# Two of the four channel folds of a gated cross-attention and expert kernel: added within SBUF by DMA instead of by GpSimd

## The chip, the cores and the metric

The kernel runs on one core of a Trainium2 chip, in one launch. The metric is the device time of an execution in microseconds; each figure given is the median of the runs. The five engines of the core run their own instruction streams and meet only at semaphores: TensorE (PE, with its weight loads shown as PEld), VectorE (DVE), ScalarE (ACT), GpSimd (POOL) and SyncE (SP). Transfers run on 16 DMA engines, which serve the requests of all queues.

## The reference, cut to what matters

Everything is float32. `x` and the context are 8 x 128 x 256. A long convolution with gating comes first, then a mixture of eight experts of which two are used for each row:

```python
x = x + tanh(g_xattn[0]) * xattn(ctx, ctx, layernorm(x), ssm_kernel, D, 8)
x = x + tanh(g_ffn[0]) * ffn(layernorm(x), router_w, router_b, expert_w, expert_b, out_w, out_b)

def xattn(k, v, q, ssm_kernel, D, head_dim):     # 16 heads of 8 channels, L = 256
    kv = einsum('bhil,bhjl->bijhl', k_, v_)      # every pair of channels i, j of a head
    y = irfft(rfft(kv, 2L) * rfft(ssm_kernel, 2L))[..., :L]      # causal convolution along l
    out = einsum('bijhl,bhil->bjhl', y + kv * D, q_)             # sum over the 8 channels i
    return out

def ffn(x, ...):
    gates = normalised two largest of softmax(x @ router_w + router_b)
    expert_out = gelu(x @ expert_w[e] + expert_b[e])  for all 8 experts e
    return (sum over e of gates[e] * expert_out[e]) @ out_w + out_b
```

The place of the change is the sum over the eight channels i in the second line of `xattn`'s end.

## The kernel before, in words

The eight batch rows are two groups of four (`G = 2`, `BG = 4`). For each group and head, a product of context channels is formed (`products`, on POOL or DVE), convolved by TensorE with a Toeplitz matrix (`convolve`, 32 of them), and multiplied by the queries on DVE (`query_products`). The results lie in the tile `zq`: for each group eight slots, one for each channel i, each 128 partitions x 1024 float32 (4 KB a partition, 512 KB in all). The semaphore `read_out` counts the finished `query_products`.

`sum_channels(b)` (line 798) then adds the slots of one batch row on TensorE: each slot is transposed into the same PSUM bank, which accumulates (line 819). For the first group that is 8 slots by 2 halves, so 16 transposes a row. For the second group some slots have been added beforehand: `FOLDS` names pairs (source slot, target slot), and `fold` (line 411) adds slot 4 into 0 and 6 into 2 on POOL, 5 into 1 and 7 into 3 on DVE. So 4 slots are left, 8 transposes a row. PE waits in `sum_channels` for both engines' counts, `dve_folded` and `pool_folded` (lines 812 and 814).

After the convolutions, TensorE runs the experts: `experts(n, b, k)` makes one 128 x 512 result of six matmuls (lines 878 to 880: high and low parts of a split float32 in two halves), 32 blocks in all, ACT applies the gelu (line 633), DVE weights and accumulates (line 1165). Nothing is scheduled by a planner: each engine's program is written out by hand, in order. Around the change the orders are:

- POOL: `relative(3)`, `relative(4)`, `weights_low(3)` (line 402), the two folds, `relative(5)`, `relative(6)` (lines 395 and 396: prepare expert weights), `weights_low(4..6)`, `relative(7)`, two bias additions, `weights_low(7)`, `scales(3)` and the other bias additions.
- DVE: the last `query_products`, `z_low(2)`, `z_low(3)`, its two folds, then the router's choice (`choose_values` from line 1109, `choose_experts`, `weigh`) and the accumulations.
- PE: `experts(0..4)` with the router's logits between, then `sum_channels(4)` and `(5)`, `experts(5)`, `sum_channels(6)`, `experts(6)`, `sum_channels(7)`, and on with the experts.
- SP: the expert weights are loaded one expert at a time, 256 KB each, through four raw buffers (`raw_weights`, line 307). The last one, expert 7, waits for `weights_low(3)`, the instruction that stands ahead of POOL's folds.

POOL issues no DMA in this kernel.

Of the kernel before, what the change touches and what calls it, by code (L numbers as in the profile page):

```python
# [30 lines left out]
ALU = mybir.AluOpType  # L31
# [12 lines left out]

RELATIVE_BY_DVE, LOW_BY_DVE = (), (1,)
FOLDED_BY_DVE = ((), (1, 3))
FOLDED_BY_POOL = ((), (0, 2))
FOLDS = ((4, 0), (5, 1), (6, 2), (7, 3), (2, 0), (3, 1), (1, 0))
WARM_UP = (12, 1, 6, 1, 5, 1)
EARLY = 2  # L50
# [3 lines left out]
def flamingo_kernel(nc, x, ctx_in, g_xattn, g_ffn, ssm_kernel, ssm_d, router_w, router_b, expert_w, expert_b,  # L54
                    out_w, out_b, out):
    B, S, L = x.shape
    H = ssm_kernel.shape[0]
# [14 lines left out]
    with ExitStack() as stack:  # L72
# [3 lines left out]
        def sem(name):  # L76
            return stack.enter_context(nc.semaphore(name))
# [55 lines left out]
        zq = zq_t[:, :].rearrange("p (g i n a) -> p g i n a", g=G, i=HD, n=P)  # L133
# [57 lines left out]
        identity_ready = sem("identity_ready")  # L191
        twice_ready = sem("twice_ready")
        pool_products_ready = sem("pool_products_ready")
        pool_folded = sem("pool_folded")
        inverse_std_ready = sem("inverse_std_ready")
        variances_ready = sem("variances_ready")
        late_query_scales_ready = sem("late_query_scales_ready")
# [39 lines left out]
        dve_folded = sem("dve_folded")  # L237
# [6 lines left out]
        read_out = sem("read_out")  # L244
# [145 lines left out]
        def relative(eng, e, done):  # L390

            eng.wait_ge(last_rows_in, 16 if e < EARLY else 32)
            eng.wait_ge(bias_in[e], 16)
            r = e % RAW
            eng.tensor_tensor(raw[:, r, 0, :], raw[:, r, 0, :], wlast[:, e, :], ALU.subtract)
            eng.tensor_tensor(raw[0:P - 1, r, 1, :], raw[0:P - 1, r, 1, :], wlast[0:P - 1, e, :],
                              ALU.subtract).then_inc(done, 1)

        def weights_low(eng, e, done):

            eng.wait_ge(weights_high_ready, e + 1)
            eng.tensor_tensor(w_lo[:, :, e, :], raw[:, e % RAW], w_hi[:, :, e, :].bitcast(F32),  # L402
                              ALU.subtract).then_inc(done, 1)

        def folded(eng, g, i):

            for engine, done in ((FOLDED_BY_DVE, dve_folded), (FOLDED_BY_POOL, pool_folded)):
                if i in engine[g]:
                    eng.wait_ge(done, sum(len(f) for f in engine[:g]) + engine[g].index(i) + 1)

        def fold(eng, g, i, done):

            eng.wait_ge(read_out, (g + 1) * H)
            for j, (_, into) in enumerate(FOLDS[:i]):
                if into in FOLDS[i] or FOLDS[j][0] in FOLDS[i]:
                    folded(eng, g, j)
            src, dst = FOLDS[i]
            terms = zq[:, g].rearrange("p i n a -> p i (n a)")
            eng.tensor_tensor(terms[:, dst], terms[:, dst], terms[:, src], ALU.add).then_inc(done, 1)  # L419

        @block.gpsimd
        def _(pool):
# [88 lines left out]
            relative(pool, 3, weights_relative)  # L511
            relative(pool, 4, weights_relative)
            weights_low(pool, 3, weights_low_ready)
            fold(pool, 1, 0, pool_folded)
            fold(pool, 1, 2, pool_folded)
            relative(pool, 5, weights_relative)
            relative(pool, 6, weights_relative)
            for n in range(4, 7):
# [214 lines left out]
        def _(pe):  # L733
# [47 lines left out]
            def convolve(n):  # L781

                g, h = divmod(n, H)
                for i, (first, _) in enumerate(TOEP):
                    if n == first:
                        pe.wait_ge(toeplitz_in[i], 16)
                if by_vector(n):
                    pe.wait_ge(dve_products_ready, BY_VECTOR.index(n) + 1)
                else:
                    pe.wait_ge(pool_products_ready, n + 1 - sum(by_vector(m) for m in range(n)))  # L790
                ring_free(n)
                y = ring[n % RING][:, 0:NP * CB].rearrange("p (n a) -> p n a", a=CB)
                src = kv[:, n % SLOTS, 0:NP]
                within, past = toep[:, h, P:2 * P], toep[:, h, 0:P]
                pe.matmul(y, within, src, start=True, stop=False)  # L795
                pe.matmul(y[:, :, BG:CB], past, src[:, :, 0:BG], start=False, stop=True).then_inc(convolved, 1)  # L796

            def sum_channels(b):

                g = b // BG  # L800

                if b % BG == 0:
                    pe.wait_ge(read_out, (g + 1) * H)

                if b >= 2:
                    pe.wait_ge(x1_ready, b - 1)
                if b == BG:
                    pe.wait_ge(logits_evacuated, 1)
                if b == BG + 1:
                    pe.wait_ge(indices_ready, 1)  # L810
                if FOLDED_BY_DVE[g]:
                    pe.wait_ge(dve_folded, sum(len(i) for i in FOLDED_BY_DVE[:g + 1]))
                if FOLDED_BY_POOL[g]:
                    pe.wait_ge(pool_folded, sum(len(i) for i in FOLDED_BY_POOL[:g + 1]))
                gone = [FOLDS[i][0] for i in FOLDED_BY_DVE[g] + FOLDED_BY_POOL[g]]
                slots = [i for i in range(HD) if i not in gone]
                for c in range(C):
                    for i in slots:
                        last = pe.matmul(red[b % 2][:, P * c:P * (c + 1)], zq[:, g, i, :, BG * c + b % BG], ident[:, :],  # L819
                                         is_transpose=True, start=(i == 0), stop=(i == slots[-1]))  # L820
                last.then_inc(summed, 1)
# [116 lines left out]
            convolve(16)  # L938
            convolve(17)
            sum_channels(0)  # L940
            sum_channels(1)
            for n in range(18, 22):
                convolve(n)
            sum_channels(2)
            sum_channels(3)
            for n in range(22, 29):
# [65 lines left out]
        def _(dve):  # L1012
# [67 lines left out]
            def z_low(b):  # L1080

                dve.wait_ge(z_high_ready, b + 1)
                dve.tensor_tensor(zT_lo[:, b].rearrange("p c n -> p (c n)"), zbanks[b][:, 0:L],
                                  zT_hi[:, b].rearrange("p c n -> p (c n)").bitcast(F32),
                                  ALU.subtract).then_inc(z_low_ready, 1)
# [19 lines left out]
            def choose_values(g):  # L1105

                dve.wait_ge(logit_rows_ready, g + 1)
                for b in range(BG):
                    dve.max(topv[:, b, :], lgv[:, b, :]).then_inc(tops_ready, 1)
                dve.wait_ge(tops_ready, BG * (g + 1))  # L1110
                dve.tensor_copy(tops, topv).then_inc(tops_copied, 1)
                dve.wait_ge(tops_copied, g + 1)
                if g:
                    dve.wait_ge(gap_tanh_ready, g)
                dve.tensor_tensor(gap[:, :], topv[:, :, 0], tops[:, :, 1], ALU.subtract).then_inc(gap_ready, 1)
# [98 lines left out]
            query_products(31)  # L1214
            z_low(2)
            z_low(3)
            fold(dve, 1, 1, dve_folded)
            fold(dve, 1, 3, dve_folded)
            choose_values(0)
            choose_experts(0)  # L1220
            weigh(0)
# [82 lines left out]
```

## Time and profile before

| | |
|---|---|
| median of 3 runs | 113.68 us (113.64, 113.68, 114.54) |
| span of the profiled execution, first to last instruction | 112.1 us |
| PE, DVE, ACT, POOL busy | 104.3, 89.6, 57.7, 61.8 us |
| DMA moved | 10.00 MB |

The profiled execution's own time is listed as its span alone; the median of the timed runs is 1.6 us above it, which is what lies around the span. Times in the rows count from the span's start. A matmul's shown duration includes its passage through the pipeline, so the distance between starts, and not the duration, tells how fast TensorE goes on.

### The profile page before, as it was taken

To read this page: it belongs to the slowest core of one execution; us is meant where nothing else is said; L and a number is where in the kernel's file an instruction comes from. 1 tells how busy PE (TensorE), PEld (TensorE's weight loads), DVE (VectorE), ACT (ScalarE), POOL (GpSimd) and SP (SyncE) were. 2 spreads that over 40 slices of the span, in tenths; PEclk is the share of its full clock that TensorE was granted. 3 is DMA by queue.
4 is the path that set the end of the run, shared out by engine and by line. 5 is a ranking of instruction groups with operands and counts; after the bars stand their busy time and mean duration, and the time that the engine had idled before them with its cause. 6 is when DMAs were issued, how large, how long until landed. Compare 5 with 4: busy or idle time off the path is not lost.

```text
span 112.1 us, 1945 instructions
## 1 busy us (share of the span) xinstructions
PE 104.3 (93%) x586; PEld 89.4 (80%) x586; DVE 89.6 (80%) x295; ACT 57.7 (51%) x145; POOL 61.8 (55%) x82
## 2 busy tenths in 40 slices
PE   4946999999999999999999999999999999999970
PEld 4936988788989977867788888887788888888960
DVE  0166699999999999999999979688189987767860
ACT  4051749265418095674469697965444352442510
POOL 4015798999999959999999999900000000000000
PEclk9996799999999999999999999999999999999999
DMA  2845999557837451003000000000000111010122
GB/s 68 266 153 168 264 369 337 175 146 213 249 114 223 137 152 49 0 3 94 0 6 0 0 0 0 0 0 0 0 0 6 47 47 27 19 50 11 36 60 80
DMA packets 11091, 10.00 MB, mean 89 GB/s; under 512 B 1314, under 2 KB 11082, under 8 KB 11082
## 3 DMA queue, kind: packets, MB, share of 16 engines
q1 hardware_dynamic: 9570, 8.78, 26.5%
q10 hardware_dynamic: 1512, 1.12, 3.3%
q8 instruction: 4, 0.07, 0.3%
q14 instruction: 5, 0.04, 0.1%
HBM read 8.82 MB, written 1.07 MB: 88 GB/s over the span
## 4 chain that ended last, share of the span: by engine, by line
PE 50%; DVE 22%; POOL 12%; DMA 7%; issue 5%; ACT 1%; SPq 1%; DVEq 0%; POOLq 0%
PE ring L878 11%; PE ring L880 11%; PE ring L879 11%; DVE zq_t L1065 6%; POOL zq_t L419 5%; DVE zq_t L1067 5%; DMA ctx_t<-in_ctx 4%; PE red L819 3%; DVE kv_t L387 3%; DMA dcol<-in_L_xattn_D 2%; DVE zq_t L1070 2%; DVE zq_t L1069 2%; PE red L745 2%; PE zbank L922 2%; POOL kv_t L387 2%
## 5 line engine op out<-in xcount | busy, mean ns | idle before, releaser
L1165 DVE SCALAR_TENSOR_TENSOR mix_t<-ring,ctxT_t,mix_t 128x256 f32<-128x256 f32 x53 | 25.4, 482 | 6.0 <-ACT ring L633 4.3
L633 ACT ACTIVATE ring<-ring 128x512 f32<-128x512 f32 (+1 forms) x32 | 18.1, 567 | 18.6 <-PE ring L880 18.5
L387 POOL TENSOR_TENSOR kv_t<-ctxT_t 128x320 f32<-128x320 f32 x25 | 21.5, 886 | 8.4 <-ACT ctxT_t L545 6.0
L878 PE MATMUL ring<-w_hi_t,zT_hi_t 128*128 128x512 f32 (+1 forms) x64 | 25.5, 399 | 0.0
L880 PE MATMUL ring<-w_hi_t,zT_lo_t 128*128 128x512 f32 (+1 forms) x64 | 24.6, 384 | 0.0
L879 PE MATMUL ring<-w_lo_t,zT_hi_t 128*128 128x512 f32 (+1 forms) x64 | 24.6, 384 | 0.0
L795 PE MATMUL ring<-kv_t,toep_t 128*128 128x288 f32 x64 | 21.4, 416 | 0.0
L796 PEld LDWEIGHTS ring<-kv_t,toep_t 128*128 128x128 f32 x64 | 12.2, 190 | 3.4
L880 PEld LDWEIGHTS ring<-w_hi_t,zT_lo_t 128*128 128x128 f32 x64 | 12.0, 188 | 2.5
L878 PEld LDWEIGHTS ring<-w_hi_t,zT_hi_t 128*128 128x128 f32 x64 | 12.0, 188 | 2.2
L879 PEld LDWEIGHTS ring<-w_lo_t,zT_hi_t 128*128 128x128 f32 x64 | 12.1, 189 | 1.9
L1065 DVE TENSOR_TENSOR zq_t<-ring,qT_t 128x256 f32<-128x256 f32 x32 | 13.1, 408 | 0.1
L796 PE MATMUL ring<-kv_t,toep_t 128*128 128x144 f32 x64 | 13.1, 286 | 0.0
L819 PEld LDWEIGHTS red<-ident,zq_t 128*128 128x128 f32 x96 | 11.3, 193 | 0.8 <-issue 0.6
L819 PE MATMUL red<-ident,zq_t 128*128 128x128 f32 x96 | 11.6, 276 | 0.2 <-POOL zq_t L419 0.2
L1067 DVE TENSOR_TENSOR zq_t<-ring,qT_t 128x192 f32<-128x192 f32 x32 | 10.9, 342 | 0.0
L795 PEld LDWEIGHTS ring<-kv_t,toep_t 128*128 128x128 f32 x64 | 9.8, 190 | 0.6 <-issue 0.2
L402 POOL TENSOR_TENSOR w_lo_t<-ctx_t,w_hi_t 128x512 fp32r<-128x512 f32 x7 | 9.2, 1325 | 0.0
L739 PE MATMUL ring<-ident 128*128 128x128 f32 x25 | 5.8, 387 | 1.6 <-POOL ident L475 1.6
L556 ACT ACTIVATE qT_t<-x_t 128x256 f32<-128x256 f32 x8 | 3.3, 412 | 7.0 <-DVE x_t L1078 7.0
L419 POOL TENSOR_TENSOR zq_t<-zq_t 128x1024 f32<-128x1024 f32 x2 | 6.7, 3380 | 0.0
L745 PE MATMUL red<-ident,ctx_t 128*128 128x128 f32 x16 | 4.1, 410 | 2.5 <-DMA ctx_t<-in_ctx 2.5
(139 smaller groups left out, 182.4 us busy)
## 6 DMA issues: line engine op xcount, KB each, us to landing
ctx_t<-in_L_ffn_expert_w SPq DMA_DIRECT2D x8, 256.0 KB, 4.3
toep_t<-kpad_dram SPq DMA_DIRECT2D x3, 512.0 KB, 6.7
x_t<-in_x SPq DMA_DIRECT2D x8, 128.0 KB
out<-x_t SPq DMA_DIRECT2D x7, 128.0 KB
wlast_t<-in_L_ffn_expert_w SPq DMA_DIRECT2D x1, 768.0 KB, 6.3
ctx_t<-in_ctx ACTq DMA_DIRECT2D x2, 256.0 KB, 3.1
zq_t<-in_x ACTq DMA_DIRECT2D x2, 256.0 KB, 4.6
ctx_t<-in_ctx SPq DMA_DIRECT2D x2, 256.0 KB, 4.7
```

The source lines that it names most:

```text
L387: eng.tensor_tensor(dst, head.unsqueeze(1).to_broadcast([P, HB + 1, HD * CB]), windows(ctxT_t, g, h, HB + 1), ALU.mult).then_inc(done, 1)
L419: eng.tensor_tensor(terms[:, dst], terms[:, dst], terms[:, src], ALU.add).then_inc(done, 1)
L633: act.activation(y, y, ACT.Gelu_apprx_tanh).then_inc(gelu_ready, 1)
L795: pe.matmul(y, within, src, start=True, stop=False)
L796: pe.matmul(y[:, :, BG:CB], past, src[:, :, 0:BG], start=False, stop=True).then_inc(convolved, 1)
L819: last = pe.matmul(red[b % 2][:, P * c:P * (c + 1)], zq[:, g, i, :, BG * c + b % BG], ident[:, :], is_transpose=True, start=(i == 0), stop ...
L878: pe.matmul(y, hi, whi, start=(c == 0), stop=False)
L879: pe.matmul(y, hi, wlo, start=False, stop=False)
L880: last = pe.matmul(y, lo, whi, start=False, stop=(c == C - 1))
L1065: dve.tensor_tensor(terms(HB * P, [[P * CB, HB]], H, HD), pairs, windows(qT_t, g, h, HB).rearrange("p d (i a) -> p d i a", i=HD), ALU.mult)
L1067: dve.tensor_tensor(terms(H, [[(P + H) * CB, HB - 1]], H, HD), pairs[:, 1:HB], q[:, 0:HD].unsqueeze(1).to_broadcast([P, HB - 1, HD, CB]), ...
L1165: dve.scalar_tensor_tensor(out=acc, in0=block_bank(n)[:, L * e:L * (e + 1)], scalar=gate, in1=acc, op0=ALU.mult, op1=ALU.add).then_inc(mix ...
```

## The change

The two folds that POOL added with its own instructions are issued by POOL as two DMAs from SBUF to SBUF that add to their destination (`accum_op`). Each moves 128 x 1024 float32. Each has a semaphore of its own, for which `sum_channels` waits in place of `pool_folded`. The two DVE folds are the same, and so is every other instruction. The helper `fold` loses its generality (waits among folds, of which none applied).

```diff
-FOLDED_BY_POOL = ((), (0, 2))
+FOLDED_BY_DMA = ((), (0, 2))
...
-        def fold(eng, g, i, done):
-
-            eng.wait_ge(read_out, (g + 1) * H)
-            for j, (_, into) in enumerate(FOLDS[:i]):
-                if into in FOLDS[i] or FOLDS[j][0] in FOLDS[i]:
-                    folded(eng, g, j)
+        def landed(g, i):
+
+            return folds_landed[sum(len(f) for f in FOLDED_BY_DMA[:g]) + FOLDED_BY_DMA[g].index(i)]
+
+        def slots_of(g, i):
+
+            terms = zq[:, g].rearrange("p i n a -> p i (n a)")
             src, dst = FOLDS[i]
-            terms = zq[:, g].rearrange("p i n a -> p i (n a)")
-            eng.tensor_tensor(terms[:, dst], terms[:, dst], terms[:, src], ALU.add).then_inc(done, 1)
+            return terms[:, dst], terms[:, src]
+
+        def fold(dve, g, i):
+
+            dve.wait_ge(read_out, (g + 1) * H)
+            into, other = slots_of(g, i)
+            dve.tensor_tensor(into, into, other, ALU.add).then_inc(dve_folded, 1)
+
+        def fold_on_the_way(pool, g, i):
+
+            pool.wait_ge(read_out, (g + 1) * H)
+            into, other = slots_of(g, i)
+            pool.dma_start(into, other, accum_op=ALU.add).then_inc(landed(g, i), 16)
...
-            fold(pool, 1, 0, pool_folded)
-            fold(pool, 1, 2, pool_folded)
+            fold_on_the_way(pool, 1, 0)
+            fold_on_the_way(pool, 1, 2)
...
-                if FOLDED_BY_POOL[g]:
-                    pe.wait_ge(pool_folded, sum(len(i) for i in FOLDED_BY_POOL[:g + 1]))
-                gone = [FOLDS[i][0] for i in FOLDED_BY_DVE[g] + FOLDED_BY_POOL[g]]
+                for i in FOLDED_BY_DMA[g]:
+                    pe.wait_ge(landed(g, i), 16)
+                gone = [FOLDS[i][0] for i in FOLDED_BY_DVE[g] + FOLDED_BY_DMA[g]]
```

On POOL's stream, between `weights_low(3)` (`w_lo_t`) and `relative(5)` (`ctx_t`, which also waits for that expert's bias), this changes:

```order
 L402 TENSOR_TENSOR w_lo_t<-ctx_t,w_hi_t 128x2x256 [waits weights_high_ready]
-L419 TENSOR_TENSOR zq_t<-zq_t 128x1024 [waits read_out] x2
+L425 DMA zq_t<-zq_t 128x1024 [waits read_out] x2
 L395 TENSOR_TENSOR ctx_t<-ctx_t,wlast_t 128x256 [waits bias_in5,last_rows_in]
 L396 TENSOR_TENSOR ctx_t<-ctx_t,wlast_t 127x256
```

The two additions are gone and two DMA issues stand in the same place; nothing was moved past them.

On PE's stream, `experts(4)` (into `obank`) and `sum_channels(4)` and `(5)` (`zq_t`) stood so before:

```order
L880 MATMUL obank<-w_hi_t,zT_lo_t 128x512
L819 MATMUL red<-ident,zq_t 128x128 [waits dve_folded,logits_evacuated,pool_folded,x1_ready,read_out]
L819 MATMUL red<-ident,zq_t 128x128 x7
L819 MATMUL red<-ident,zq_t 128x128 [waits dve_folded,pool_folded,indices_ready,x1_ready]
L819 MATMUL red<-ident,zq_t 128x128 x7
L878 MATMUL ring<-w_hi_t,zT_hi_t 128x512 [waits mixed_in]
```

and now, with the line numbers six higher:

```order
L825 MATMUL red<-ident,zq_t 128x128 [waits dve_folded,fold_landed0,logits_evacuated,fold_landed1,x1_ready,read_out]
L825 MATMUL red<-ident,zq_t 128x128 x7
L825 MATMUL red<-ident,zq_t 128x128 [waits fold_landed0,dve_folded,fold_landed1,indices_ready,x1_ready]
L825 MATMUL red<-ident,zq_t 128x128 x7
```

The first transpose of `sum_channels(4)` waits for both landings, and all later PE work is queued behind it.

## Rows read from the trace of the kernel before

**Rows 1.** The page: span, and busy time, share and instructions of each engine.

```profile
span 112.1 us, 1945 instructions
PE 104.3 (93%) x586; PEld 89.4 (80%) x586; DVE 89.6 (80%) x295; ACT 57.7 (51%) x145; POOL 61.8 (55%) x82
```

**Rows 2.** Windows: length, busy by PE, PEld, DVE, ACT, POOL; clock, DMA share, GB/s.

```profile
56.00:64.00 8.00, 7.78 (x51) 6.93 (x51) 7.65 (x19) 6.55 (x19) 8.00 (x10) 1.00 0.01 2
64.00:72.00 8.00, 8.00 (x39) 6.65 (x38) 6.03 (x14) 6.72 (x16) 7.75 (x12) 1.00 0.00 0
72.00:90.00 18.00, 18.00 (x94) 14.68 (x93) 13.88 (x48) 8.72 (x21) 1.09 (x2) 1.00 0.03 8
90.00:107.00 17.00, 16.99 (x100) 14.76 (x98) 12.99 (x31) 7.33 (x15) 0.00 (x0) 1.00 0.11 31
```

**Rows 3.** The chain of waits, 48 to 59 us: start, length, what.

```profile
49.51 2.79 POOL zq_t L419
...
52.87 3.38 POOL zq_t L419
56.24 0.14 issue
56.38 2.04 PE red L819 x16
```

**Rows 4.** Timeline of PE around the sums of channels: start, duration, operation.

```profile
55.77 0.39 PE L880 MATMUL obank<-w_hi_t,zT_lo_t 128*128 128x512 f32 x1
56.38 2.04 PE L819 MATMUL red<-ident,zq_t 128*128 128x128 f32 x16 [0.22 <-POOL zq_t L419]
...
59.40 0.40 PE L880 MATMUL ring<-w_hi_t,zT_lo_t 128*128 128x512 f32 x1
59.64 1.05 PE L819 MATMUL red<-ident,zq_t 128*128 128x128 f32 x8
```

**Rows 5.** Timeline of DVE, then POOL: the four folds one by one.

```profile
49.45 1.21 DVE L419 TENSOR_TENSOR zq_t<-zq_t 128x1024 f32<-128x1024 f32 x1
...
50.58 3.40 DVE L419 TENSOR_TENSOR zq_t<-zq_t 128x1024 f32<-128x1024 f32 x1
...
49.51 3.39 POOL L419 TENSOR_TENSOR zq_t<-zq_t 128x1024 f32<-128x1024 f32 x1
...
52.87 3.37 POOL L419 TENSOR_TENSOR zq_t<-zq_t 128x1024 f32<-128x1024 f32 x1
```

**Rows 6.** Timeline of POOL, then of ACT, behind the folds.

```profile
56.20 0.72 POOL L395 TENSOR_TENSOR ctx_t<-ctx_t,wlast_t 128x256 f32<-128x256 f32 x1
...
57.65 0.63 ACT L579 ACTIVATE w_hi_t<-ctx_t 128x512 fp32r<-128x512 f32 x1 [0.87 <-POOL ctx_t L396]
```

**Rows 7.** Expert 7's load: SP's issue; size and time from issue to landing.

```profile
49.63 0.37 SPq L307 DMA_DIRECT2D ctx_t<-in_L_ffn_expert_w  x1
...
ctx_t<-in_L_ffn_expert_w SPq DMA_DIRECT2D x1, 256.0 KB, 2.7
```

**Rows 8.** Windows: that load alone on the DMA engines; and one full microsecond earlier.

```profile
50.50:52.00 1.50, 1.50 (x8) 1.09 (x6) 1.50 (x2) 0.64 (x2) 1.50 (x1) 1.00 0.62 175
15.00:16.00 1.00, 1.00 (x7) 0.84 (x6) 1.00 (x6) 0.18 (x1) 1.00 (x3) 1.00 1.09 387
```

**Rows 9.** Source rows: SP's slowest repeated issue; then groups by line: POOL and DVE alike.

```profile
L369 SPq DMA_DIRECT2D out<-x_t x7: 603/604/660, 86.3 to 107.6; - x7
...
L402 POOL TENSOR_TENSOR w_lo_t<-ctx_t,w_hi_t 128x512 fp32r<-128x512 f32 x7 | 9.2, 1325 | 0.0
...
L402 DVE TENSOR_TENSOR w_lo_t<-ctx_t,w_hi_t 128x512 fp32r<-128x512 f32 x1 | 0.9, 860 | 0.0
```

**Rows 10.** Timeline of PE, and windows before and after: an idle stretch and the clock.

```profile
9.31 1.12 PE L745 MATMUL red<-ident,ctx_t 128*128 128x128 f32 x4 [2.45 <-DMA ctx_t<-in_ctx]
...
6.85:9.31 2.46, 0.01 (x2) 0.01 (x1) 2.28 (x9) 1.52 (x6) 1.18 (x2) 1.00 0.64 211
9.31:12.60 3.29, 3.29 (x16) 3.29 (x17) 2.37 (x7) 1.07 (x3) 1.53 (x2) 0.50 0.70 192
```

More of the change, by code:

```diff
@@ L193, in flamingo_kernel @@
         pool_products_ready = sem("pool_products_ready")
-        pool_folded = sem("pool_folded")
+        folds_landed = [sem(f"fold_landed{i}") for i in range(sum(len(f) for f in FOLDED_BY_DMA))]
         inverse_std_ready = sem("inverse_std_ready")
@@ L403, in weights_low @@
                               ALU.subtract).then_inc(done, 1)
[L405 to L409, printed above, removed]
-        def fold(eng, g, i, done):
-            eng.wait_ge(read_out, (g + 1) * H)
-            for j, (_, into) in enumerate(FOLDS[:i]):
-                if into in FOLDS[i] or FOLDS[j][0] in FOLDS[i]:
-                    folded(eng, g, j)
-            src, dst = FOLDS[i]
-            terms = zq[:, g].rearrange("p i n a -> p i (n a)")
-            eng.tensor_tensor(terms[:, dst], terms[:, dst], terms[:, src], ALU.add).then_inc(done, 1)
+        def landed(g, i):
+            return folds_landed[sum(len(f) for f in FOLDED_BY_DMA[:g]) + FOLDED_BY_DMA[g].index(i)]
+        def slots_of(g, i):
+            terms = zq[:, g].rearrange("p i n a -> p i (n a)")
+            src, dst = FOLDS[i]
+            return terms[:, dst], terms[:, src]
[7 more added lines that the diff above has]
+            pool.dma_start(into, other, accum_op=ALU.add).then_inc(landed(g, i), 16)
         @block.gpsimd
@@ L1216, in _ @@
             z_low(3)
-            fold(dve, 1, 1, dve_folded)
-            fold(dve, 1, 3, dve_folded)
+            fold(dve, 1, 1)
+            fold(dve, 1, 3)
             choose_values(0)
```

## The prediction, made before the changed kernel was run

> **What bounds the kernel now.** I read the page first: PE is busy 104.3 of 112.1 us, more than any other engine [rows 1]. The windows by stage say where that holds: from 64 to 107 us PE is busy all the time at full clock, while DVE, ACT and POOL have room, and the DMA engines are nearly idle [rows 2]. Between 56 and 64 us PE lacks 0.22 us. The chain of waits shows why: it runs through POOL's two folds, which follow each other from 49.51 to 56.24 us, and enters PE at `sum_channels(4)` at 56.38 us [rows 3]. So POOL's second fold is what PE waits for, and nothing behind it makes PE wait until the last microseconds.
>
> How long does PE wait there? The timeline gives it by the distance of starts. Where nothing holds PE up, the transposes begin 0.24 us behind the last matmul (59.40 to 59.64). Ahead of `sum_channels(4)` it is 0.61 us (55.77 to 56.38) [rows 4]. **The folds cost PE 0.37 us now**, and without any wait the transposes would begin at 56.01 us. This is all that the change can take away. And since PE goes on without a break from there, each microsecond by which the folds come later than 56.01 us lengthens the kernel by as much.
>
> **The change part by part.** *POOL's two additions go* (2 x 3.38 us). What follows on POOL begins at 56.20 us now and may begin some 4 us earlier; ACT, which waits 0.87 us for one of these results, gains that [rows 6]. I cost both at nothing: the work of PE covers them, and it does not wait for ACT or POOL in these stages [rows 2].
>
> *DVE's folds become shorter.* One by one, the four folds take turns: DVE's first needs 1.21 us, its second, begun at 50.58, ends only at 53.98; POOL's first needs 3.39 us though it began beside DVE's [rows 5]. An order that explains the four rows is DVE 1.2, POOL 2.2, DVE 1.1, POOL 2.3 us, one holding up the other. Without POOL's additions DVE ends its folds at about 51.9 us instead of 54.0. Worth nothing at the end either: PE's wait ends with the last fold of the four, and the router's choice behind them on DVE feeds accumulations for which PE does not wait here.
>
> *Two DMAs come in.* POOL is free for them at 49.51 us, as it is now. Their landing is the sum that decides, and this trace holds no DMA issued by POOL and none that adds. So I bound each part.
>
> - Issue. Lower bound: SP's issue of the expert load, 0.37 us [rows 7]. Upper bound: as long as POOL's whole addition, 3.38 us. I take 1.0 us: SP's slowest repeated issue is 0.66 us, and for the same subtraction POOL takes 1325 ns where DVE takes 860, a factor of 1.54 [rows 9].
> - From the issue's end to the first data: expert 7's load was issued from 49.63 to 50.00 us, and its data begin with the window at 50.50, so 0.5 us [rows 7, 8]. First data of fold 0: 49.51 + 1.0 + 0.5 = 51.0 us. The second issue ends at 51.5 us, while the first fold still moves, so it costs nothing more.
> - The expert load itself: 256 KB take 0.62 of 1.50 us, so 0.93 us of all 16 engines [rows 8]. It is issued at the same moment as the folds, and about 0.6 us of it will be left at 51.0.
> - Movement. Two folds are 2 x 512 KB = 1.05 MB to be written. By the expert load's row, a pass over that much takes 4 x 0.93 = 3.7 us; by the best full microsecond, 387 GB/s at a share of 1.09, so 355 GB/s for a share of 1, it takes 2.95 us [rows 8]. A copy reads each byte once. A fold must bring in the old value of its target as well, two reads for each write, so I double: **5.9 us** by the better row, 7.4 by the other. I take 5.9, since the folds' runs of 4 KB a partition are longer than those of either row.
> - Tail: the expert load's data are over by 52.0 us and it has landed at 49.63 + 2.7 = 52.33, so 0.35 us [rows 7, 8]; and PE begins 0.14 us behind the release [rows 3].
>
> Sum: 51.0 + 0.6 + 5.9 + 0.35 + 0.14 = 58.0 us against 56.38 now. PE begins `sum_channels(4)` **1.6 us later**. The profiled span of 112.1 us would be 113.7. The median of the runs lies 1.6 us above that span, which stays, so 113.68 + 1.6 = **115.3 us**. With the other bounds, one at a time: movement at 7.4 us gives 116.8; an issue of 0.37 us 114.7; issues of 3.38 us each put the second fold's data at 56.8 us, its half of 5.9 behind them, and PE at 60.2: 117.5.
>
> On the doubling, the Trainium skill has a sentence of its own: "Collectives: The Full Stack", on the bandwidth ceiling, holds that a DMA reduction runs at half the rate of a copy because it reads two sources through one ring, and not because the addition is slow. No run here shows it yet; it agrees with the doubled term.
>
> What stands behind the wait: PE's queue as a whole, so DVE (`residual(4)` behind its accumulations) and ACT's statistics move with it. They have the same room to PE's later needs as before, so I add nothing for them.
>
> **The rivals.** *1. The folds are hidden* (not slower). If the old value costs the DMA engines no time of its own, a pass is 2.95 to 3.7 us, and PE could begin at 51.0 + 0.6 + 2.95 + 0.49 = 55.0 to 55.8 us. That is before 56.01, so the whole 0.37 us is gained: **113.3 us**. The point from which it decides: with all else as above, the two movements together must stay under 3.9 us. For it: the DMA engines have nothing else to do, a share of 0.01 between 56 and 64 us [rows 2]. Against it: twice the reads, and 49.51 us as the earliest start.
>
> Here the Trainium skill gives an estimate that speaks against my forecast: "DMA: Bandwidth & Descriptors", in its anatomy of one DMA from GpSimd, puts such a DMA at about 2.0 us plus bytes over 436 GB/s, so two copies of 512 KB behind each other would land 4.4 us after the issue, at 53.9 us; with the bytes doubled, at 56.3, as now. By that rule the time would be 113.3 to 113.7 us. Expert 7's load took 2.7 us [rows 7], where the rule gives an estimate of 2.6, so the trace agrees for a load that SP issued; for POOL no row does.
>
> *2. DVE holds up the issue.* The rows of the four folds show that POOL and DVE make each other wait for a whole instruction [rows 5]. If POOL's work on the issue is stopped in the same way, it begins when DVE's two folds are over, at 49.45 + 2 x 1.21 = 51.87 us. Data then begin at 53.4 us, the expert load is gone, and PE begins at 53.4 + 5.9 + 0.49 = 59.8 us: 3.4 us late, **117.1 us**. PE would then have idled 3.8 us. After 2.46 idle us at 6.85 the clock stood at 0.50, the lower of the two levels (1.2 of 2.4 GHz), from 9.31 to 12.60 us [rows 10]; 3.29 us at half the clock lose another 1.6: **118.7 us**. The likely case has 2.0 us of idle time, below the one that the row shows, so I price no clock there.
>
> The Trainium skill's "SBUF — State Buffer", on who interferes with whom, states that GpSimd cannot write its descriptors while DVE holds the port pair that they share, which is this rival; but also that a two-input tensor_tensor takes only the read side of it, which the writing of descriptors would not need. The alternating rows agree with the lock; whether an issue is held up no row shows.
>
> *3. The change does nothing*: not possible, as both DMAs stand in POOL's stream and PE waits for both.
>
> **How the numbers follow.** A measurement of this kernel can tell about 1% (1.14 us) from no change, so the lines are 112.5 and 114.8 us. The forecast, with its own range of 114.6 to 117.5 us, has a chance of 0.43, of which 0.07 stay under 114.8. Rival 1 has 0.32: 0.30 within 1%, and 0.02 for a gain that I can't see, since 0.37 us is only 0.3%. Rival 2 has 0.17. The remaining 0.08 are for transfers still slower than that, beyond 119 us. Faster by over 1%: 0.02. Within 1%: 0.30 + 0.07 = 0.37. Slower: 0.36 + 0.17 + 0.08 = 0.61. The range begins at 113.2, below rival 1, and ends at 117.9, in the middle of rival 2's two prices; it leaves out half of rival 2, the 0.08 and little else.
>
> **What would show it.** In the changed kernel's profile: DVE's folds at 1.2 us each, ending by 52 us; POOL's `relative(5)` at about 51.5 us; two DMA issues of POOL with their time to landing, 8.3 us from 49.5 for the second; an idle stretch of PE ahead of `sum_channels(4)` released by a DMA, about 2 us long; and the same busy PE with no new wait from there to the end. I am wrong if that stretch is missing (rival 1), if POOL's issues begin or end only with DVE's folds or the clock falls behind the stretch (rival 2), or if some later PE wait appears, which would mean that the weights' preparation, ACT or DVE had less room than the windows show.

## The result, and the profile after

The changed kernel takes 115.12 us (median of 4 runs, 114.52 to 116.09); the kernel before, run beside it, 113.66 us (4 runs). The ratio is 1.0134, 95% interval 1.0089 to 1.0179: **slower, by 1.5 us**; 115.3 us was forecast. The rows below are of an execution of 114.52 us.

The page: the span, the busy times, the queue of POOL's DMAs (packets, MB, share of 16 engines over the span), and their issues (KB each, median us to landing).

```profile
span 112.5 us, 1948 instructions
PE 103.8 (92%) x586; PEld 88.9 (79%) x586; DVE 88.9 (79%) x295; ACT 57.6 (51%) x145; POOL 58.1 (52%) x82
...
q0 software_dynamic: 288, 1.05, 4.7%
...
zq_t<-zq_t POOLq DMA_DIRECT2D x2, 512.0 KB, 6.2
```

They answer to [rows 1]: POOL has lost 3.7 us of busy time, and the span is longer. The queue's 4.7% of 112.5 us are 5.29 us of all 16 engines for the two folds, that is, the time for which 16 busy engines would do this work.

The chain of waits, in answer to [rows 3] (start, length, what):

```profile
48.82 0.07 POOL zq_t L425
48.89 0.66 issue
49.55 7.02 DMA zq_t<-zq_t
56.57 0.14 issue
56.71 2.01 PE red L825 x16
```

And PE's timeline, in answer to [rows 4]:

```profile
55.04 0.39 PE L886 MATMUL obank<-w_hi_t,zT_lo_t 128*128 128x512 f32 x1
56.71 2.01 PE L825 MATMUL red<-ident,zq_t 128*128 128x128 f32 x16 [1.29 <-DMA zq_t<-zq_t]
```

The folds are still what PE waits for, now as a DMA. From the last matmul to the transposes it is 1.67 us; less the 0.24 of an unhindered start, PE loses 1.43 us where it lost 0.37: **1.06 us more**. This execution also reached the place 0.73 us earlier than the one before (55.04 against 55.77); POOL's issues too began 0.75 us earlier than its folds had (48.76 against 49.51), so the lead comes from ahead of anything that was changed. 112.1 - 0.73 + 1.06 = 112.43, and the span is 112.5: the two spans alone would hide most of the loss. From the first transpose to the end it is 55.7 and 55.8 us (112.1 - 56.38 and 112.5 - 56.71), so nothing behind the wait has become longer.

POOL, then DVE, at the folds, in answer to [rows 5, 6]:

```profile
48.76 1.92 POOL L425 DMA_DIRECT2D zq_t<-zq_t  x2
50.12 1.33 POOL L395 TENSOR_TENSOR ctx_t<-ctx_t,wlast_t 128x256 f32<-128x256 f32 x1
50.83 2.39 POOL L396 TENSOR_TENSOR ctx_t<-ctx_t,wlast_t 127x256 f32<-127x256 f32 x1
51.70 2.21 POOL L395 TENSOR_TENSOR ctx_t<-ctx_t,wlast_t 128x256 f32<-128x256 f32 x1
```

```profile
L419 DVE TENSOR_TENSOR zq_t<-zq_t x2: 1206/1993/2780, 48.7 to 49.9; 128x1024 f32<-128x1024 f32 x2
...
52.56 0.39 DVE L1115 MAX8 zbank<-red 128x8 f32<-128x8 f32 x4
```

The two issues take 1014 and 1132 ns, while DVE folds. DVE's first fold takes 1206 ns, its second 2780: `relative(5)` and `(6)` have moved up beside it, and their instructions, 0.72 us each in [rows 6], stretch as well.

Windows, in answer to [rows 8] and [rows 2]:

```profile
50.00:51.00 1.00, 1.00 (x6) 0.83 (x5) 1.00 (x1) 0.59 (x1) 1.00 (x3) 1.00 0.78 249
52.00:53.00 1.00, 1.00 (x8) 0.89 (x8) 0.96 (x6) 0.12 (x1) 1.00 (x2) 1.00 1.06 209
55.00:56.00 1.00, 0.42 (x2) 0.00 (x0) 0.86 (x3) 0.54 (x2) 0.83 (x1) 1.00 0.96 188
...
56.00:64.00 8.00, 7.29 (x48) 6.65 (x49) 6.99 (x17) 5.82 (x18) 5.20 (x6) 1.00 0.01 2
64.00:72.00 8.00, 8.00 (x39) 6.62 (x38) 5.08 (x12) 6.36 (x15) 6.42 (x10) 1.00 0.00 0
72.00:90.00 18.00, 18.00 (x93) 14.66 (x92) 13.84 (x47) 9.05 (x21) 1.07 (x2) 1.00 0.03 8
90.00:107.00 17.00, 16.99 (x98) 14.71 (x97) 12.99 (x31) 7.32 (x15) 0.00 (x0) 1.00 0.11 31
```

The DMA engines are full from 51 to nearly 56 us, and from 52 us on they move about 200 GB/s. Behind 56 us PE's busy time from 64 to 107 is what it was, and its clock stays at 1.00. The waits of PE, then of POOL, behind the folds:

```profile
PE red L825 <- DMA zq_t<-zq_t: 1.3, 1, 1.3
...
POOL w_lo_t L402 <- ACT w_hi_t L585: 4.3, 3, 2.1
```

The time that POOL gained has become a wait for ACT.

### The profile page after: what moved, and what is told of

Read it like the earlier page. It is cut to its first block, busy times and chain, and to the rows that moved or that the text cites. A ratio compares the mean times of both kernels' runs of the same rounds, so it can differ in the third digit from the quotient of the medians.

```text
span 112.5 us, 1948 instructions
## 1 busy us (share of the span) xinstructions
PE 103.8 (92%) x586; PEld 88.9 (79%) x586; DVE 88.9 (79%) x295; ACT 57.6 (51%) x145; POOL 58.1 (52%) x82
## 3 DMA queue, kind: packets, MB, share of 16 engines
q10 hardware_dynamic: 1512, 1.12, 3.2%
## 4 chain that ended last, share of the span: by engine, by line
PE 50%; DVE 22%; DMA 12%; POOL 7%; issue 4%; ACT 1%; SPq 1%; DVEq 0%; POOLq 0%
PE ring L884 11%; PE ring L886 11%; PE ring L885 11%; DVE zq_t L1071 6%; DMA zq_t<-zq_t 6%; DVE zq_t L1073 5%; DMA ctx_t<-in_ctx 4%; PE red L825 3%; DVE kv_t L387 3%; DMA dcol<-in_L_xattn_D 2%; DVE zq_t L1076 2%; DVE zq_t L1075 2%; PE red L751 2%; PE zbank L928 2%; POOL kv_t L387 2%
## 5 line engine op out<-in xcount | busy, mean ns | idle before, releaser
L402 POOL TENSOR_TENSOR w_lo_t<-ctx_t,w_hi_t 128x512 fp32r<-128x512 f32 x7 | 9.9, 1414 | 4.3 <-ACT w_hi_t L585 4.3
L396 POOL TENSOR_TENSOR ctx_t<-ctx_t,wlast_t 127x256 f32<-127x256 f32 x8 | 8.6, 1078 | 0.0
L395 POOL TENSOR_TENSOR ctx_t<-ctx_t,wlast_t 128x256 f32<-128x256 f32 x8 | 7.9, 992 | 0.0
```

## The experiments

The kernel before had medians of 113.53, 113.45 and 113.32 us in the three sessions; every ratio is to the kernel before. The time around the span differs between executions of one kernel (1.7 to 3.2 us in these sessions), so the median span is given too where it says more; for the kernel before it is 111.5 us in each session. The theory: the movement alone sets the landing, and it is twice a copy's because the old value is read too. The rivals: the issue on POOL, the queue, the load that moves beside the folds.

**Plain copies** (edit to the changed kernel; it leaves the two additions out of the result):

```diff
-            pool.dma_start(into, other, accum_op=ALU.add).then_inc(landed(g, i), 16)
+            pool.dma_start(into, other).then_inc(landed(g, i), 16)
```

> The changed kernel with the two DMAs as plain copies in place of accumulations (the sums of four channels are therefore left out of the result). Theory of the wait (PE waits for the second fold's landing, and the accumulation's second read doubles the movement): movement falls from 5.3 us of all 16 engines to 2.7 to 3.0, the second DMA lands about 4.4 us after its issue instead of 7.0, PE's wait at sum_channels(4) is gone, about 113.3 us (ratio to the kernel before 0.997). Rival, the queue (issuing from GpSimd costs a fixed time, in the wait or around the span, whatever is moved): landing stays at 6 to 7 us, or PE's wait is gone and the time is still about 114.7 or more. Rival, held up by DVE: landing still later than 56 us because the issue waits, about 115.

Measured: 112.70 us, ratio 0.9940 (0.9904 to 0.9976). The queue's row, two windows and PE's timeline:

```profile
q0 software_dynamic: 288, 1.05, 2.3%
```

```profile
51.00:52.00 1.00, 1.00 (x7) 0.59 (x6) 1.00 (x1) 0.27 (x1) 0.70 (x2) 1.00 1.00 376
53.00:54.00 1.00, 1.00 (x6) 0.82 (x5) 0.93 (x12) 0.40 (x2) 1.00 (x2) 1.00 0.98 401
```

```profile
55.24 0.40 PE L886 MATMUL obank<-w_hi_t,zT_lo_t 128*128 128x512 f32 x1
55.48 1.94 PE L825 MATMUL red<-ident,zq_t 128*128 128x128 f32 x16
```

The same bytes cost 2.3% of 111.2, so 2.56 us of 16 engines, half of 5.29; the rate is twice as high; and PE starts 0.24 us behind, with no wait at all. So what an accumulation costs above a copy decides the sign of the change; that this is the reading of the old value, and not the adding, is argued: no run separates the two. The second copy landed 5.1 us after its issue, where 4.4 was expected, still 0.7 us before PE's start. Of the 0.7 us that the ratio gives, only 0.37 was to be had at this wait; the interval, 0.3 to 1.1 us, includes that. The issues are also shorter, 538 and 774 ns, but that is at most 0.8 of the 7.8 us from first issue to last landing.

**The queue by itself**: the kernel before, with two accumulating DMAs between dead slots of the first group, at POOL's end.

```diff
...
+            pool.wait_ge(summed, BG)
+            dead = zq[:, 0].rearrange("p i n a -> p i (n a)")
+            pool.dma_start(dead[:, 4], dead[:, 5], accum_op=ALU.add).then_inc(unused[0], 16)
+            pool.dma_start(dead[:, 6], dead[:, 7], accum_op=ALU.add).then_inc(unused[1], 16)
+            for done in unused:
+                pool.wait_ge(done, 16)
```

> The kernel before, with GpSimd's own folds, and in addition two accumulating DMAs of the same size between slots that nobody reads any more, behind all of GpSimd's work, at about 73 us, where the DMA engines are idle and no engine waits for them. Theory of the wait: nothing changes, 113.7 us, ratio 1.000 within 0.4%. Rival, the queue: what the use of GpSimd's DMA queue costs around the span appears here too, 0.4 to 1.4 us. The two DMAs alone on the engines should show the movement once more: 5.3 us of all 16, second landing about 6.5 us after its issue.

Measured: 113.49 us, ratio 0.9985 (0.9949 to 1.0021). The queue's row, POOL's issues, and two windows:

```profile
q0 software_dynamic: 288, 1.05, 5.0%
```

```profile
72.50 1.06 POOL L530 DMA_DIRECT2D zq_t<-zq_t  x1
73.29 1.20 POOL L531 DMA_DIRECT2D zq_t<-zq_t  x1
```

```profile
74.00:75.00 1.00, 1.00 (x8) 0.91 (x7) 0.61 (x2) 1.00 (x4) 0.48 (x1) 1.00 1.04 197
...
76.00:77.00 1.00, 1.00 (x6) 0.84 (x5) 0.95 (x3) 0.52 (x1) 0.00 (x0) 1.00 1.07 197
```

The DMAs as such cost nothing where nobody waits for them. Here DVE does no fold (it is not idle, but its instructions are short), and the issues take as long as beside the folds; in the changed kernel both issues were over at 50.7 us, DVE's folds only at 52.6. So the folds do not hold them up. Alone on the engines the pair fills them from 74.0 us, 1.5 us after the first issue, and moves at 197 GB/s; the queue's 5.0% of 111.6 us are 5.6 us, somewhat more than the 5.3 expected. It lands 4.8 and 6.6 us after its issues, the last at 79.9, 7.4 us behind the first issue; in the changed kernel it is 7.8. The second landing is 2.6 us behind the first, half of the pair's movement: the two are served one behind the other.

**The changed kernel again**, with more runs:

> The changed kernel unaltered, timed again to narrow its interval (1.0089 to 1.0179 so far) and to stand beside the next three on one chip. Theory of the wait: PE's wait at sum_channels(4) is longer than before by 1.1 us in the profiled execution, so the ratio should come out near 1.0095 (1.1 of 113.6). Rival: a further cost beside the wait, ratio 1.013 or more again.

Measured: 114.80 us, ratio 1.0135 (1.0092 to 1.0178). In its profile the wait is

```profile
55.20 0.39 PE L886 MATMUL obank<-w_hi_t,zT_lo_t 128*128 128x512 f32 x1
57.09 0.57 PE L825 MATMUL red<-ident,zq_t 128*128 128x128 f32 x3 [1.51 <-DMA zq_t<-zq_t]
```

so 57.09 - 55.20 - 0.24 = 1.65 us, 1.28 more than before; the two traces of this kernel differ by 0.2 us. For the kernel before, the trace of the unused DMAs holds a second stall, of 0.37 us again (55.28 to 55.89, less 0.24). The expected 1.0095 did not come: the ratio stands for 1.5 us once more, which is what the expectation set for a further cost. By the median spans, 112.9 against 111.5, it is 1.4 us. The stall explains 1.06 to 1.28 of that; where the remaining 0.1 to 0.4 us lie stays open.

**Expert 7's load behind the landings**, to clear the DMA engines:

```diff
+            if e == E - 1:
+                for done in folds_landed:
+                    sp.wait_ge(done, 16)
             sp.dma_start(raw[:, e % RAW], expert_w[e].rearrange("(c p) n -> p c n", c=C)).then_inc(weights_in[e], 16)
```

> The changed kernel; SP holds the load of expert 7's weights back until both folds have landed, so nothing shares the DMA engines with them. Theory of the wait, with the load's movement of 0.6 to 0.9 us lying in the folds' way: the second fold lands 0.6 to 0.9 us earlier, 6.2 to 6.5 us after its issue (6.6 when the two ran alone at 73 us), PE's wait falls from 1.4 to 0.6 to 0.8 us, 0.6 us less than the changed kernel. Rival, the two don't disturb each other: the same time as the changed kernel. The weights of expert 7 are then there at about 59 us and worked on at 61, so no new wait is expected.

Measured: 115.05 us, ratio 1.0105 (1.0065 to 1.0145); the 0.6 us did not come.

```profile
PE red L828 <- DMA zq_t<-zq_t: 0.7, 1, 0.7
...
POOL ctx_t L398 <- DMA ctx_t<-in_L_ffn_expert_b: 5.7, 1, 5.7
```

PE's wait did shrink, from 1.3 to 0.7 us, and the folds landed 7.3 us after the first issue, instead of 7.8 and, in the repeated run, 8.0: the load costs them 0.5 to 0.7 us. But expert 6's bias stands behind that load on SP. POOL waited 5.7 us for it, what stands behind it up to `scales(3)` came later, and the chain of this run leads through it to PE's transposes in `z_transposed` at 70.82 us. From the first transpose to the end it is 56.5 us (112.1 - 55.60), 0.7 more than in the changed kernel: what the DMA engines gave, the queue behind SP took.

**The same load, biases ahead of it** (each bias is issued right behind its own expert's load, so that only expert 7's two wait):

```diff
-            for e in range(RAW, E):
+            for e in range(RAW, E - 1):
                 raw_weights(sp, e)
-                if e > RAW:
-                    raw_bias(sp, e - 1)
+                raw_bias(sp, e)
+            for done in folds_landed:
+                sp.wait_ge(done, 16)
+            raw_weights(sp, E - 1)
             raw_bias(sp, E - 1)
```

> The run that held expert 7's load back also held expert 6's bias back, which stands behind that load on SP; GpSimd waited 5.7 us for it and its later work became PE's wait at z_transposed(4). Here each bias is issued behind its own expert's load, and only expert 7's load and bias wait for the landings. Theory of the wait, with the load in the folds' way: the second fold lands 6.5 us after its issue instead of 7.0 to 7.2, PE's wait falls from 1.4 to 1.65 us to 0.8 to 0.9, no wait at z_transposed(4), ratio 1.003 to 1.006 against 1.0135 of the changed kernel. Rival, the time lies elsewhere: ratio 1.010 or more again.

Measured: 115.56 us, ratio 1.0187 (1.0132 to 1.0242), a miss. Its chain has one long piece, the last of POOL's instructions beside it ends at 54.98 us, and PE has a new wait:

```profile
49.03 7.05 DVE zq_t L421 x2
```

```profile
53.13 1.85 POOL L404 TENSOR_TENSOR w_lo_t<-ctx_t,w_hi_t 128x512 fp32r<-128x512 f32 x1
```

```profile
PE ring L886 <- DVE mix_t L1173: 1.0, 1, 1.0
PE red L827 <- DMA zq_t<-zq_t: 0.7, 1, 0.7
```

The sums start as expected. But with the bias there at once, POOL goes through `relative(5)`, `(6)` and `weights_low(4)` without a pause, and DVE's two folds beside them take 7.05 us instead of 3.91. This is no taking of turns: POOL's five instructions begin 0.7 us apart, their length without DVE's folds [rows 6], and DVE's second fold ends 1.1 us behind the last of them, at 56.08. The router's choice comes that late, and PE then waits 1.0 us for the accumulations, for which it does not wait in the changed kernel.

**The issues ahead of `weights_low(3)`**:

```diff
-            weights_low(pool, 3, weights_low_ready)
             fold_on_the_way(pool, 1, 0)
             fold_on_the_way(pool, 1, 2)
+            weights_low(pool, 3, weights_low_ready)
```

> The changed kernel with the two issues ahead of weights_low(3) on GpSimd. They then go out when DVE has finished the products, about 0.6 us earlier, and the load of expert 7, which waits for weights_low(3), no longer lies ahead of them on the DMA engines (0.6 us). Theory of the wait: the second fold lands 1.0 to 1.2 us earlier and PE's wait falls from 1.4 to 0.2 to 0.4 us, 113.6 us, the time of the kernel before. Rival, the queue: still 114.7 or more. A later wait is possible: weights_low(3) ends at about 52 us and is needed by the fifth block of experts at 53.9 us; if DVE's folds hold it up beyond that, PE waits there.

Measured: 114.38 us, ratio 1.0048 (1.0017 to 1.0079); better than the change, but by less than was expected.

```profile
48.10 2.01 POOL L425 DMA_DIRECT2D zq_t<-zq_t  x2 [0.89 <-DVE zq_t L1076]
```

```profile
51.49 0.37 SPq L307 DMA_DIRECT2D ctx_t<-in_L_ffn_expert_w  x1
```

POOL must still wait for DVE's last query product, so the issue begins at 48.10 us. Expert 7's load, which waits for `weights_low(3)`, now leaves at 51.49 instead of 48.89 and falls into the middle of the movement: the second fold lands 7.3 us after its issue, against 6.5 without the load, and PE still loses 1.4 us (54.68 to 56.31, less 0.24). That is 1.0 us more than before, and so is the median span, 112.5 us; against the change's 112.9 the gain is 0.4 us, where about 1.1 was expected.

**The sums later**: one expert block more ahead of `sum_channels(4)`.

```diff
+            experts(5, *BLOCKS[5])
             sum_channels(4)
             sum_channels(5)
-            experts(5, *BLOCKS[5])
```

> The changed kernel with sum_channels(4) and (5) behind experts(5) on PE, so that PE has a block of experts to do while the folds land. Theory of the wait: the wait for the DMA is gone; experts(5) needs the bank that DVE's first accumulation sets free at about 56.2 us, so PE waits 0.9 us for DVE instead of 1.4 for the DMA, 0.5 us less than the changed kernel. Rival, the loss lies elsewhere than in this wait: no gain.

Measured: 114.27 us, ratio 1.0051 (1.0016 to 1.0087): by the ratios 0.9 us less than the change, where 0.5 was expected.

```profile
55.59 0.50 PE L884 MATMUL ring<-w_hi_t,zT_hi_t 128*128 128x512 f32 x1 [0.77 <-DVE mix_t L1171]
...
57.09 2.85 PE L825 MATMUL red<-ident,zq_t 128*128 128x128 f32 x24
```

The wait for the DMA is gone, so it was the cause. In its place the block that moved up waits 0.77 us for DVE (0.9 was expected), whose choice and first accumulations come behind its folds.

**One DMA for both folds**:

```diff
-            fold_on_the_way(pool, 1, 0)
-            fold_on_the_way(pool, 1, 2)
+            pool.wait_ge(read_out, 2 * H)
+            pairs = zq[:, 1].rearrange("p i n a -> p i (n a)")
+            pool.dma_start(pairs[:, 0:3:2], pairs[:, 4:7:2], accum_op=ALU.add).then_inc(folds_landed[0], 16)
...
-                for i in FOLDED_BY_DMA[g]:
-                    pe.wait_ge(landed(g, i), 16)
+                if FOLDED_BY_DMA[g]:
+                    pe.wait_ge(folds_landed[0], 16)
```

> The changed kernel with one accumulating DMA over both pairs of slots (128 x 2 x 1024) instead of two. If the second issue is hidden behind the first fold's movement, as the prediction priced it, the landing of all is about where it was, 0 to 0.5 us earlier or later, and the time the same. If the issue of twice as many rows takes twice as long before its first data move, landing comes about 1 us later and the time rises by 1 us.

Measured: 116.84 us, ratio 1.0238 (1.0183 to 1.0292). PE's timeline, and windows (the clock is the third column from the right):

```profile
57.56 3.55 PE L826 MATMUL red<-ident,zq_t 128*128 128x128 f32 x16 [1.90 <-DMA zq_t<-zq_t]
```

```profile
57.50:58.00 0.50, 0.44 (x3) 0.47 (x4) 0.00 (x0) 0.00 (x0) 0.50 (x1) 0.78 0.00 0
58.00:61.00 3.00, 3.00 (x16) 3.00 (x15) 1.30 (x3) 1.08 (x5) 0.16 (x1) 0.50 0.02 5
```

One issue takes 1363 ns, and the DMA lands 8.4 us after its start, 0.4 to 0.6 us later than the pair, between the two cases expected; the clock was in neither. PE idles 1.90 us and then runs at 0.50, 1.2 instead of 2.4 GHz, for over 3 us: sixteen transposes need 3.55 us instead of 2.01. Two executions of six had spans of 113.2 and 113.4 us, the others 114.9 to 115.0; only one of the long ones has a trace, so whether the short ones kept the clock is not shown.

**One fold by DMA, one on POOL**:

```diff
-FOLDED_BY_DMA = ((), (0, 2))
+FOLDED_BY_DMA = ((), (0,))
+FOLDED_BY_POOL = ((), (2,))
...
             fold_on_the_way(pool, 1, 0)
-            fold_on_the_way(pool, 1, 2)
+            fold(pool, 1, 2, pool_folded)
...
```

> Fold 0 by an accumulating DMA, fold 2 by GpSimd's own addition behind the issue, DVE's two as they are. Theory of the wait: half the movement, 2.65 us, so the DMA lands about 5 us after its issue, near 54 us; GpSimd's addition takes its turn with DVE's and ends near 53 us; PE begins sum_channels(4) without a wait, 113.3 us, 0.3% under the kernel before. Rival, the queue: 114.5 or more although PE does not wait. Rival, the turns of DVE and GpSimd: GpSimd's addition ends beyond 55.5 us and PE waits for it as before, 113.7.

Measured: 113.31 us, as expected, ratio 0.9945 (0.9909 to 0.9981): **faster than both kernels**.

```profile
48.18 1.03 POOL L427 DMA_DIRECT2D zq_t<-zq_t  x1
48.99 2.64 POOL L421 TENSOR_TENSOR zq_t<-zq_t 128x1024 f32<-128x1024 f32 x1
```

```profile
54.50 0.40 PE L890 MATMUL obank<-w_hi_t,zT_lo_t 128*128 128x512 f32 x1
54.74 1.94 PE L829 MATMUL red<-ident,zq_t 128*128 128x128 f32 x16
```

POOL's fold ends at 51.6 and the DMA lands 5.5 us after its issue, at 53.7: both in time for a start at 54.74, with no wait.

**Is it the DMA, or only the fold taken from POOL?** The kernel before, with POOL's second fold given to DVE:

```diff
-FOLDED_BY_DVE = ((), (1, 3))
-FOLDED_BY_POOL = ((), (0, 2))
+FOLDED_BY_DVE = ((), (1, 3, 2))
+FOLDED_BY_POOL = ((), (0,))
...
-            fold(pool, 1, 2, pool_folded)
...
+            fold(dve, 1, 2, dve_folded)
```

> No DMA: DVE adds three folds (1, 3, 2) and GpSimd one (0). If the gain of the version with one fold each by DMA and GpSimd (ratio 0.9945) comes only from taking one fold off GpSimd, this one gains as well, 0.995 to 0.997, as all four folds end near 55.3 us. If DVE's time there is needed (its router choice starts 1.2 us later, the first accumulation ends near 57.5 to 58.5 instead of 57.4 and experts(5), due at about 57.8, waits for it), the gain is gone: 1.000 to 1.008.

Measured: 114.65 us, ratio 1.0110 (1.0054 to 1.0165): the gain is gone, and a little more than expected with it.

```profile
48.86 6.21 DVE L419 TENSOR_TENSOR zq_t<-zq_t 128x1024 f32<-128x1024 f32 x3
```

```profile
58.63 0.50 PE L877 MATMUL ring<-w_hi_t,zT_hi_t 128*128 128x512 f32 x1 [1.02 <-DVE mix_t L1164]
```

DVE has no time to give: its third fold delays the choice, and PE waits for the accumulations. The one DMA is worth having because, beyond an issue of 1.03 us on POOL, it takes the time of neither engine.

## Why the prediction was right, step by step

- **The mechanism.** Four runs show it: with half the movement the wait is gone and the kernel is not slower; with the sums later the wait is gone; unused DMAs cost nothing; and the stall (1.06 and 1.28 us more in two traces) is most of the 1.5 us.
- **The doubled movement** was right in kind and 5 to 10% high: 5.29 us, and 5.6 for the pair alone, against 5.9. The copy was taken at 2.95 and needs 2.56. The Trainium skill, "Collectives: The Full Stack", on the bandwidth ceiling (half rate because of two reads, not because of the addition), had stood beside this term: the runs agree with the half rate and can't tell its reason.
- **The other terms**, counted from the first issue: issue 1.0, measured 1.01. To the first data 1.5, measured 1.5 with the pair alone (72.50 to 74.0). Expert load 0.6, measured 0.5 to 0.7. Tail 0.35, measured 0.57 (56.0, where the movement ends, to 56.57). The sum was 8.49 us and PE starts after 7.95 (48.76 to 56.71).
- **The free start** of PE was placed 6.50 us behind POOL's start (49.51 to 56.01); it is 6.52 (48.76 to 55.28). So the stall was forecast at 2.0 us and is 1.43 to 1.65: the movement is the term that was mis-sized, and the tail took back a third of its error.
- **The number** came out closer than its parts, and that is luck. The span was forecast at 113.7 us; the four are 112.5 to 113.4, their median 112.9. The 1.6 us "around the span" were the distance from one execution's span, 112.1, to the median time of others; in the four runs 1.9 to 2.7 us lie around the span. The two errors cancel.
- **DVE's folds "at 1.2 us each, ending by 52 us"** is wrong. The step left out that POOL's next two-input instructions move up into the place of the additions and hold up DVE's second fold as these did. It cost nothing here, since the choice still came in time; in the run with the biases ahead the same effect cost a whole microsecond of PE.
- **"So I price no clock"** for 2.0 us of idle time does not hold as a rule. After 1.29 and 1.51 us the clock stayed at 1.00, but after 1.90 us it fell, though [rows 10] had shown a fall only for 2.45. Nor does the length of the idle time decide alone. In an early wait for the context, first in the changed kernel, then in the run with the issues ahead:

```profile
8.70 1.12 PE L751 MATMUL red<-ident,ctx_t 128*128 128x128 f32 x4 [2.23 <-DMA ctx_t<-in_ctx]
```

```profile
8.42 0.66 PE L751 MATMUL red<-ident,ctx_t 128*128 128x128 f32 x4 [2.29 <-DMA ctx_t<-in_ctx]
```

Behind the first the clock stood at 0.50 from 9 to 11 us and the four transposes took 1.12 us; behind the second, slightly longer wait it stayed at 1.00, and they took 0.66. Had the movement been as long as forecast, the time might have been the 116.8 us of that run; the two errors covered each other.
- **Rival 1** failed on one premise alone, that an accumulation costs the DMA engines no more than a copy; the copies bear out its condition, under 3.9 us of movement. The Trainium skill's estimate that stood beside it ("DMA: Bandwidth & Descriptors", anatomy of one DMA from GpSimd) gives with doubled bytes 6.8 us from the first issue to the last landing; alone it is 7.4, so the estimate is short by 0.6. For the two copies it gave 4.4; beside the expert load they took 5.9 (48.92 to 54.8).
- **Rival 2**: the issue is not held up. The Trainium skill's "SBUF — State Buffer", on who interferes with whom, says that a two-input tensor_tensor takes the read side only; the issues of 1.01 and 1.13 us beside the folds agree, against 1.06 and 1.20 where DVE does no fold. Its second half, the falling clock, lay nearer than its chance said.

## What to carry to other kernels

Price an accumulating DMA at twice the movement of a copy (5.3 to 5.6 us against 2.6 here), and lay its landing against the consumer's free start: here one fold fits under the cover and is a gain, two do not. A DMA that takes work from a busy engine also pulls forward what stands behind that work, so look at whom the pulled-up instructions will meet. And do not move a load without reading what is queued behind it: twice here a shorter wait for the folds brought another wait elsewhere.

## What the runs showed of the hardware that was not expected

- Two DVE folds, 2.4 us of work by the 1.2 us of an undisturbed one, took 7.05 us when five two-input instructions of POOL ran back to back beside them. POOL's kept their pace; DVE's second fold ended only behind them all.
- Two accumulating DMAs issued 0.8 us apart are served one behind the other: alone, the second landed 2.6 us behind the first, half of the pair's movement. Merging them into one of twice the size did not make the landing earlier, but later.
- An accumulating DMA takes POOL longer to issue than a copy of the same shape: 1.01 and 1.13 us against 0.77 and 0.54.
- After nearly equal idle stretches of 2.23 and 2.29 us TensorE's clock once fell to 0.50 and once stayed at 1.00.
